# Where an exponential is kept: from SBUF into two PSUM banks, in an attention and expert kernel

## The chip, the cores and the metric

The kernel runs on one core of a Trainium2 chip. The metric is the time of one execution on the device, in microseconds. Before the change it is 1335.91 us, the median of three runs (1334.32 to 1335.96). Another execution was profiled.

## The reference

32 rows of 128 x 1024 numbers pass through two stages, each added to its input.

The first stage is an autocorrelation attention. The row `x`, layer-normed, is Q; the context is K and V. In each of the 1024 channels the correlation of Q and K over the 128 positions is taken through a Fourier transform. The nine largest of the 128 delays are kept, their values go through a softmax, and the output is the sum of V shifted by these delays, with these weights:

```python
corr = ifft(fft(q) * conj(fft(k))).real
w, idx = top_k(corr, 9)
w = softmax(w)
out = sum over i: w[i] * v[min(idx[i] + position, 127)]
```

The second stage is a mixture of 64 experts of rank 16: scores = xn @ Wr.T, the softmax of the 16 largest scores makes the gates, h = xn @ A for all 1024 rank columns, and the output is 2 * ((h * gate) @ B). Matrix products keep nearly full precision: each operand is split into a high and a low part, and three products are added.

## The kernel before

One row is two units `u` of 512 channels (`s` = 0 and 1). The body of the loop treats three rows at a time: attention of row i (`att`), the way back of row i-1 (`back`), the experts of row i-2 (`ffn`). Each engine has its own instruction list, written out by hand; an engine runs its list in order, and semaphores (`wait_ge`, `then_inc`) tie the lists together. Nothing is planned by a scheduler, so the order around the change is the order of the lines.

In one half-row TensorE's list is: transposes of the weights `w` of the previous unit (L414); transposes for the experts (L358); the inverse transform of an older unit (`ze`, `zo`); the two transforms of the weights (WE, then WO, L348 to L350); half of an expert product (`h_group` or `y_half`); the correlation of this unit (L467, into `P_CORR`); the transform KO; the rest of the expert product; then `start_unit` for the next unit: the transform KE of its context and Q of its row.

The PSUM banks: `P_Q` (bank 6) holds Q; `P_KE` and `P_CORR` share bank 7; the third group of `h`, with the 64 expert scores as its last columns, lies in bank 2.

VectorE multiplies `P_Q` by the real part of KE into the SBUF tile `zf` (L802), later adds `qs` to it (L816), and `zf` is the stationary operand of the correlation. GpSimd makes `qs` from a copy of Q that ScalarE swapped by halves. Between these two VectorE instructions lie `res` (L808, waits for a load of `x`) and `we` (L812).

After the correlation comes `choose_delays` on VectorE (L693 to L720): the eight largest per 128 delays (L696), the negated maximum (L699), marking of the eight (L701), the ninth (L705, L709), the product of marks and exponentials with its sum (L714, four instructions), the reciprocal and the scaling (L720). ScalarE makes the exponentials (L583) into `w` between, after the marking. The semaphore `top_step` counts five steps per unit; the fourth is the end of L714. `gates` (L731 to L750) does the same for the 64 expert scores, with the exponential at L569.

GpSimd has tensor operations in SBUF alone: products, sums, and the low parts of the split operands, among them L673 (`ze_lo`) and L675 (`zo_lo`).

The helper `alone` puts a wait ahead of a VectorE instruction in a form with a register count.

Of the kernel before, what the change touches and what calls it, by code (L numbers as in the profile page):

```python
# [31 lines left out]
L = 128  # L32
# [7 lines left out]
EXPERTS, RANK, CHOSEN = 64, 16, 16  # L40
# [8 lines left out]
TAKEN = -3.0e38  # L49
# [49 lines left out]
def build(nc: bass.Bass, x, ctx, a_t, wr_t, b_t, plain_c, split_c, sign_c, out):  # L99
# [6 lines left out]
    with stack:  # L106
# [58 lines left out]
        g_neg = sb("g_neg", [L, 1])  # L165
        g_rest = sb("g_rest", [L, EXPERTS])
        g_mark = sb("g_mark", [L, EXPERTS])
        g_exp = sb("g_exp", [L, EXPERTS])
        gate = sb("gate", [L, EXPERTS])
        g_sum = sb("g_sum", [L, 1])  # L170
        g_inv = sb("g_inv", [L, 1])
# [8 lines left out]
        P_Q = bank[6]  # L180
        P_OUT = (bank[0], bank[2])
        P_KE = P_CORR = bank[7]


        split_flat = split[:, :, :].rearrange("p n l -> p (n l)")
# [58 lines left out]
            sem(n) for n in ("mv1", "mv2", "wt_lo", "t_lo", "zc", "marked8", "w_ready", "x2"))  # L244
        q_real, e_real, o_real = sem("q_real"), sem("e_real"), sem("o_real")
        gates_marked, gated, result = (sem(n) for n in ("gates_marked", "gated", "result"))

        ln1_step, ln2_step, top_step, gate_step = (sem(n) for n in ("ln1_step", "ln2_step", "top_step", "gate_step"))

# [95 lines left out]
        def _(pe):  # L345
# [39 lines left out]
            def start_unit(u):  # L385

                pe.wait_ge(c_hi, u + 1)
                pe.wait_ge(c_lo, u + 1)
                after(pe, marked8, u)
                after(pe, w_exp, u)  # L390
                three(P_KE[:, :], const("even_fwd_v"), pair(c_op), True, True).then_inc(ke_mm, 1)
                pe.wait_ge(q_hi, u + 1)
                pe.wait_ge(q_lo, u + 1)
                after(pe, q_real, u)
                after(pe, q_swapped, u)
                three(P_Q[:, :], const("even_fwd"), pair(q_op), True, True).then_inc(q_mm, 1)

            start_unit(0)
# [88 lines left out]
        def _(act):  # L487
# [31 lines left out]
            def body(m, k, att, back, ffn, more):  # L519
                i = 2 * m + k  # L520
                j = i - 2
                for s in range(2):
                    u = 2 * i + s
                    v = u - 1
                    prev = back if s == 0 else att
                    if att:

                        act.wait_ge(ke_mm, u + 1)
                        after(act, e_real, u - 1)
                        copy(ke_r[0:HALF, s, :], P_KE[0:HALF, :])  # L530
                        copy(ke_r[HALF:L, s, :], P_KE[0:HALF, :]).then_inc(ke_r_out, 1)
                    if prev:
                        act.wait_ge(wt_mm, v + 1)
                        after(act, wo_mm, v)
                        copy(wt_op[0][:, :], P_WT[:, :]).then_inc(wt_hi, 1)
                    if ffn:
                        for h in range(2):
                            act.wait_ge(t_mm, 4 * j + 2 * s + h + 1)
                            if h == 0:

                                if s == 0:
                                    after(act, y_mm, 2 * j)
                                else:
                                    act.wait_ge(h_mm, 3 * (j + 1))
                            copy(t_op[0][:, 4 * h:4 * h + 4, :].rearrange("p c l -> p (c l)"), P_T[h][:, :])\
                                .then_inc(t_hi, 1)
                    if att:
                        act.wait_ge(q_mm, u + 1)
                        after(act, zc, u)
                        swapped(qs, P_Q).then_inc(q_swapped, 1)  # L550

                        after(act, e_terms, u - 1)
                        copy(ke_i[0:HALF, s, :], P_KE[HALF:L, :])
                        nc.scalar.activation(ke_i[HALF:L, s, :], P_KE[HALF:L, :], ACT.Copy, scale=sign[HALF:L, :])\  # L554
                            .then_inc(ke_i_out, 1)
                    if prev:
                        act.wait_ge(we_mm, v + 1)
                        after(act, ze, v)
                        swapped(we_s, P_WE).then_inc(we_swapped, 1)
                        act.wait_ge(wo_mm, v + 1)  # L560
                        after(act, zo, v)
                        swapped(wo_s, P_WO).then_inc(wo_swapped, 1)
                    if att and (s == 0 or more):
                        split_q_hi(u + 1, 1 - s, i + s)
                    for n in jobs_of(m, i, s, 0):
                        stage_hi(n)
                    if ffn and s == 0:
                        act.wait_ge(gates_marked, j + 1)
                        nc.scalar.activation(g_exp[:, :], P_H[2][:, GROUPS[2][1] - GROUPS[2][0] - EXPERTS:  # L569
                                                                 GROUPS[2][1] - GROUPS[2][0]],  # L570
                                             ACT.Exp, bias=g_neg[:, :]).then_inc(gate_exp, 1)
                    if prev:
                        act.wait_ge(ze, v + 1)
                        after(act, out_mm, v)
                        copy(ze_op[0][:, :], we[:, :]).then_inc(ze_hi, 1)
                        act.wait_ge(zo, v + 1)
                        copy(zo_op[0][:, :], wo[:, :]).then_inc(zo_hi, 1)
                    if att and (s == 0 or more):
                        split_c_hi(u + 1, 1 - s, i + s)
                    if att:  # L580
                        act.wait_ge(marked8, u + 1)
                        for t in range(NT):
                            last = nc.scalar.activation(w[:, t, :], P_CORR[:, t * L:(t + 1) * L], ACT.Exp,  # L583
                                                        bias=neg_max[:, t:t + 1])
                        last.then_inc(w_exp, 1)
                    if s == 1 and back:

                        if isinstance(m, int) and i == 1:
                            act.wait_ge(lo_staged, EARLY)
                        act.wait_ge(ln2, i)  # L590
                        after(act, t_mm, 4 * (j + 1))
                        norm(act_in[:, :], res[:, 1 - k, :], 1).then_inc(ln_out, 1)
                    if att:

                        act.wait_ge(ko_mm, u + 1)
                        after(act, o_real, u)
                        after(act, o_terms, u)
                        copy(ko_r[0:HALF, :], P_KO[0:HALF, :])
                        copy(ko_r[HALF:L, :], P_KO[0:HALF, :])
                        copy(ko_i[0:HALF, :], P_KO[HALF:L, :])  # L600
                        nc.scalar.mul(ko_i[HALF:L, :], P_KO[HALF:L, :], -1.0).then_inc(ko_out, 1)
                    for n in jobs_of(m, i, s, 1):
                        stage_hi(n)
# [76 lines left out]
        def _(dve):  # L680
# [11 lines left out]
            def choose_delays(u, corr_):  # L692
# [2 lines left out]
                for t in range(NT):  # L695
                    last = nc.vector.max(top8[:, t, :], corr_[:, t * L:(t + 1) * L])  # L696
                last.then_inc(top_step, 1)
                dve.wait_ge(top_step, 5 * u + 1)
                nc.vector.tensor_scalar(neg_max[:, :], top8[:, :, 0], -1.0, None, ALU.mult)  # L699
                for t in range(NT):  # L700
                    last = nc.vector.match_replace(rest[:, t, :], top8[:, t, :], corr_[:, t * L:(t + 1) * L], TAKEN)  # L701
                last.then_inc(marked8, 1)
# [8 lines left out]
                dve.wait_ge(top_step, 5 * u + 3)  # L711
                dve.wait_ge(w_exp, u + 1)
                for t in range(NT):
                    last = stt(w[:, t, :], rest[:, t, :], TAKEN, w[:, t, :], ALU.is_equal, ALU.mult,  # L714
                               accum_out=w_sum[:, t:t + 1])
                last.then_inc(top_step, 1)
                dve.wait_ge(top_step, 5 * u + 4)
# [11 lines left out]

            def gates(j):  # L730

                at = GROUPS[2][1] - GROUPS[2][0] - EXPERTS
                score = P_H[2][:, at:at + EXPERTS]
                alone(dve, h_mm, 3 * j + 1)
                nc.vector.max(g8a[:, :], score).then_inc(gate_step, 1)
                dve.wait_ge(gate_step, 6 * j + 1)
                nc.vector.tensor_scalar(g_neg[:, :], g8a[:, 0:1], -1.0, None, ALU.mult)
                nc.vector.match_replace(g_rest[:, :], g8a[:, :], score, TAKEN).then_inc(gates_marked, 1)
                alone(dve, gates_marked, j + 1)
                nc.vector.max(g8b[:, :], g_rest[:, :]).then_inc(gate_step, 1)  # L740
                alone(dve, gate_step, 6 * j + 2)
                nc.vector.match_replace(g_mark[:, :], g8b[:, :], g_rest[:, :], TAKEN).then_inc(gate_step, 1)
                dve.wait_ge(gate_step, 6 * j + 3)
                dve.wait_ge(gate_exp, j + 1)
                stt(gate[:, :], g_mark[:, :], TAKEN, g_exp[:, :], ALU.is_equal, ALU.mult, accum_out=g_sum[:, :])\
                    .then_inc(gate_step, 1)
                dve.wait_ge(gate_step, 6 * j + 4)
                nc.vector.reciprocal(g_inv[:, :], g_sum[:, :]).then_inc(gate_step, 1)
# [26 lines left out]
            def body(m, k, att, back, ffn, more):  # L775
                i = 2 * m + k
                j = i - 2
                for s in range(2):
# [20 lines left out]
                    if att:  # L799
                        dve.wait_ge(ke_r_out, u + 1)  # L800
                        dve.wait_ge(q_swapped, u + 1)
                        tt(zf[:, :], P_Q[:, :], ke_r[:, s, :], ALU.mult).then_inc(q_real, 1)  # L802
                    if back:

                        dve.wait_ge(out_mm, z + 1)
# [7 lines left out]
                    if att:  # L813
                        dve.wait_ge(q_real, u + 1)
                        dve.wait_ge(q_terms, u + 1)
                        tt(zf[:, :], zf[:, :], qs[:, :], ALU.add).then_inc(zc, 1)  # L816
                    if prev:
                        after(dve, zo_lo, v)
                        dve.wait_ge(wo_swapped, v + 1)
# [51 lines left out]
```

## Time and profile before

| | |
|---|---|
| median of the runs | 1335.91 us |
| profiled execution, its own time | 1335.79 us |
| its span, first to last instruction | 1334.0 us |
| mean granted TensorE clock | 0.983 |
| TensorE busy | 1231.4 us, 92% |
| VectorE busy | 1090.9 us, 82% |
| ScalarE busy | 980.0 us, 73% |
| GpSimd busy | 826.9 us, 62% |

The engines are PE (TensorE), DVE (VectorE), ACT (ScalarE) and POOL (GpSimd). Rows of the timeline give start, duration and instruction; a time in square brackets is idle time of the engine before it, with the instruction that ended it. A matmul's duration reaches beyond the start of the next, as they are pipelined: for TensorE, distances between starts count. In the first 150 us the kernel also loads and splits the expert weights; from about 184 us on, each row takes 38.85 us.

### The profile page before, as it was taken

Reading aid. Unit: us, or ns where it says so; the run is one execution under the profiler, and the core shown is the slowest. Engines: PE = TensorE matmul, PEld = TensorE weight load, DVE = VectorE, ACT = ScalarE, POOL = GpSimd, SP = SyncE. Lnnn points to the kernel's source line nnn. Section 1 sums busy time; section 2 is a strip of 40 time slices with the busy share of each in tenths; the row PEclk is TensorE's granted clock in tenths of the full one; section 3 lists DMA queues with packets and bytes.
Section 4 is the critical chain, followed back from the end, with each engine's and each line's share of the span. In section 5 each row is a group of like instructions: output and inputs, shape, how many; then the busy total and the mean of one; then the engine's idle time right before and its main releaser. Section 6 shows DMA issues by size and latency. Waiting matters only on the chain.

```text
span 1334.0 us, 24056 instructions
## 1 busy us (share of the span) xinstructions
PE 1231.4 (92%) x6464; PEld 1033.1 (77%) x6464; DVE 1090.9 (82%) x3492; ACT 980.0 (73%) x1762; POOL 826.9 (62%) x774
## 2 busy tenths in 40 slices
PE   3549899999999999999999999999999999999997
PEld 2337788788888878888887888888788888878886
DVE  6788888888888888888888888888888888889842
ACT  6767777777877777787777778777777777787730
POOL 2656576676667667666766766676676667667620
PEclk9769999999999999999999999999999999999999
DMA  6221111101111110111111011111101111110000
GB/s 209 94 87 56 64 61 44 61 26 63 63 63 60 42 63 24 63 63 63 63 40 63 24 63 63 63 63 40 63 24 63 63 63 63 39 63 24 33 32 32
DMA packets 29438, 77.04 MB, mean 58 GB/s; under 512 B 4320, under 2 KB 4448, under 8 KB 29408
## 3 DMA queue, kind: packets, MB, share of 16 engines
q1 hardware_dynamic: 29408, 76.69, 16.9%
q8 instruction: 13, 0.21, 0.1%
q14 instruction: 17, 0.14, 0.0%
HBM read 59.90 MB, written 16.78 MB: 57 GB/s over the span
## 4 chain that ended last, share of the span: by engine, by line
PE 69%; DVE 23%; ACT 3%; issue 3%; DMA 1%; SPq 0%; DVEq 0%; POOL 0%; ACTq 0%; POOLq 0%
PE bank L348 20%; PE bank L350 19%; PE bank L349 19%; DVE w L714 7%; PE bank L358 4%; PE bank L467 4%; DVE rest L701 3%; DVE rest L709 3%; PE bank L414 2%; DVE top L696 2%; DVE next L705 2%; DVE w L720 2%; DVE bt_lo L764 1%; DVE aw_lo L764 1%; DMA res<-x 1%
## 5 line engine op out<-in xcount | busy, mean ns | idle before, releaser
L650 POOL TENSOR_TENSOR qs<-qs,ke_i 128x512 f32<-128x512 f32 x64 | 82.7, 1293 | 276.4 <-ACT ke_i L554 276.4
L348 PE MATMUL bank<-aw_hi,t_hi 128*128 128x288 f32 (+1 forms) x768 | 252.4, 329 | 1.1 <-DVE t_lo L795 1.1
L350 PE MATMUL bank<-aw_hi,t_lo 128*128 128x288 f32 (+1 forms) x768 | 252.5, 329 | 0.0
L349 PE MATMUL bank<-aw_lo,t_hi 128*128 128x288 f32 (+1 forms) x768 | 252.3, 329 | 0.0
L348 PE MATMUL bank<-bt_hi,t_hi 128*128 128x512 f32 x512 | 203.2, 397 | 1.7 <-DVE t_lo L795 1.1
L350 PE MATMUL bank<-bt_hi,t_lo 128*128 128x512 f32 x512 | 203.4, 397 | 0.0
L349 PE MATMUL bank<-bt_lo,t_hi 128*128 128x512 f32 x512 | 203.1, 397 | 0.0
L348 PEld LDWEIGHTS bank<-aw_hi,t_hi 128*128 128x128 f32 x768 | 144.6, 188 | 14.1 <-issue 1.3
L349 PEld LDWEIGHTS bank<-aw_lo,t_hi 128*128 128x128 f32 x768 | 144.6, 188 | 12.9
L350 PEld LDWEIGHTS bank<-aw_hi,t_lo 128*128 128x128 f32 x768 | 144.6, 188 | 11.6
L714 DVE SCALAR_TENSOR_TENSOR w<-rest,w 128x128 f32<-128x128 f32 x256 | 136.9, 587 | 2.2
L583 ACT ACTIVATE w<-bank,neg_max 128x128 f32<-128x128 f32 x256 | 73.2, 369 | 61.9 <-DVE rest L701 61.9
L348 PEld LDWEIGHTS bank<-bt_hi,t_hi 128*128 128x128 f32 x512 | 96.6, 189 | 25.6 <-ACT t_hi L489 1.3
L349 PEld LDWEIGHTS bank<-bt_lo,t_hi 128*128 128x128 f32 x512 | 96.5, 189 | 23.4
L350 PEld LDWEIGHTS bank<-bt_hi,t_lo 128*128 128x128 f32 x512 | 96.5, 188 | 23.3
L656 POOL TENSOR_TENSOR wo_s<-wo_s,ko_i 128x512 f32<-128x512 f32 x64 | 110.5, 1727 | 0.0
L625 POOL TENSOR_SCALAR rstd<-mv 128x1 f32<-128x1 f32 x64 | 12.2, 191 | 156.5 <-DVE mv L690 153.9
L489 ACT ACTIVATE ke_r<-bank 64x512 f32<-64x512 f32 x128 | 75.6, 591 | 39.7 <-PE bank L350 38.8
L489 ACT ACTIVATE ze_hi<-we 128x512 fp32r<-128x512 f32 x64 | 40.4, 631 | 79.8 <-POOL we L661 79.8
L348 PE MATMUL bank<-c_hi,split 128*128 128x512 f32 x128 | 58.7, 459 | 36.4 <-ACT w L583 19.5
L615 POOL TENSOR_TENSOR c_lo<-c,c_hi 128x512 fp32r<-128x512 f32 x64 | 84.0, 1312 | 8.6 <-ACT c_hi L489 5.4
L653 POOL TENSOR_TENSOR we_s<-we_s,ke_i 128x512 f32<-128x512 f32 x64 | 82.8, 1294 | 7.1 <-ACT we_s L489 7.1
(113 smaller groups left out, 3443.4 us busy)
## 6 DMA issues: line engine op xcount, KB each, us to landing
xa<-x SPq DMA_DIRECT2D x32, 512.0 KB, 3.3
c<-ctx SPq DMA_DIRECT2D x64, 256.0 KB, 3.6
res<-x SPq DMA_DIRECT2D x32, 512.0 KB, 3.7
out<-y SPq DMA_DIRECT2D x32, 512.0 KB, 2.9
y<-b_t SPq DMA_DIRECT2D x10, 256.0 KB, 3.1
res<-a_t SPq DMA_DIRECT2D x6, 256.0 KB, 4.3
y<-a_t SPq DMA_DIRECT2D x5, 256.0 KB, 3.2
act_in<-a_t SPq DMA_DIRECT2D x5, 256.0 KB, 4.4
```

What stands on the lines that cost most here:

```text
L348: nc.tensor.matmul(dst, st[0], mv_[0], start=start, stop=False)
L349: nc.tensor.matmul(dst, st[0], mv_[1], start=False, stop=False)
L350: return nc.tensor.matmul(dst, st[1], mv_[0], start=False, stop=stop)
L358: last = nc.tensor.transpose(P_T[h][:, c * L:(c + 1) * L], act_in[:, (4 * h + c) * L:(4 * h + c + 1) * L], ident)
L467: last = nc.tensor.matmul(P_CORR[:, t * L:(t + 1) * L], zf[:, t * L:(t + 1) * L], corr_inv, start=True, stop=True)
L489: return nc.scalar.activation(dst, src, ACT.Copy)
L583: last = nc.scalar.activation(w[:, t, :], P_CORR[:, t * L:(t + 1) * L], ACT.Exp, bias=neg_max[:, t:t + 1])
L615: tt(c_op[1][:, :], c32[:, s, :], c_op[0][:, :].bitcast(fp32), ALU.subtract).then_inc(c_lo, 1)
L650: tt(qs[:, :], qs[:, :], ke_i[:, s, :], ALU.mult).then_inc(q_terms, 1)
L653: tt(we_s[:, :], we_s[:, :], ke_i[:, 1 - s, :], ALU.mult).then_inc(e_terms, 1)
L656: tt(wo_s[:, :], wo_s[:, :], ko_i[:, :], ALU.mult).then_inc(o_terms, 1)
L714: last = stt(w[:, t, :], rest[:, t, :], TAKEN, w[:, t, :], ALU.is_equal, ALU.mult, accum_out=w_sum[:, t:t + 1])
```

## The change

Five edits go together.

1. The exponentials of the delays are written into Q's PSUM bank (`P_EXP` is `P_Q`) instead of the SBUF tile `w`, and L714 reads them there.
2. The product of Q and KE stays in place in `P_Q`; the sum with `qs` reads it there and writes `zf`.
3. The exponentials of the gates go into 64 columns of bank 2 behind the scores (`P_GEXP`), and the product with the marks reads them there. The tile `g_exp` is gone.
4. The negated maxima (`neg_max`, `g_neg`) are made by ScalarE just ahead of the exponentials, not by VectorE; ScalarE waits for the maxima and for its own result.
5. As Q's bank is now in use until the product of marks and exponentials, the matmul of the next Q waits for that (`top_step`, 5u - 1) instead of for the readers of the old Q.

```diff
@@ start_unit, on TensorE @@
-                after(pe, q_real, u)
-                after(pe, q_swapped, u)
+                after(pe, top_step, 5 * u - 1)
                 three(P_Q[:, :], const("even_fwd"), pair(q_op), True, True).then_inc(q_mm, 1)
@@ ScalarE @@
+                        act.wait_ge(gate_step, 6 * j + 1)
+                        nc.scalar.mul(g_neg[:, :], g8a[:, 0:1], -1.0).then_inc(gate_negated, 1)
+                        act.wait_ge(gate_negated, j + 1)
                         act.wait_ge(gates_marked, j + 1)
-                        nc.scalar.activation(g_exp[:, :], P_H[2][:, ...], ACT.Exp, bias=g_neg[:, :]).then_inc(gate_exp, 1)
+                        nc.scalar.activation(P_GEXP, P_SCORE, ACT.Exp, bias=g_neg[:, :]).then_inc(gate_exp, 1)
...
+                        act.wait_ge(top_step, 5 * u + 1)
+                        nc.scalar.mul(neg_max[:, :], top8[:, :, 0], -1.0).then_inc(max_negated, 1)
+                        act.wait_ge(max_negated, u + 1)
                         act.wait_ge(marked8, u + 1)
                         for t in range(NT):
-                            last = nc.scalar.activation(w[:, t, :], P_CORR[:, t * L:(t + 1) * L], ACT.Exp,
-                                                        bias=neg_max[:, t:t + 1])
+                            last = nc.scalar.activation(P_EXP[:, t * L:(t + 1) * L], P_CORR[:, t * L:(t + 1) * L],
+                                                        ACT.Exp, bias=neg_max[:, t:t + 1])
@@ choose_delays, on VectorE @@
-                dve.wait_ge(top_step, 5 * u + 1)
-                nc.vector.tensor_scalar(neg_max[:, :], top8[:, :, 0], -1.0, None, ALU.mult)
+                alone(dve, top_step, 5 * u + 1)
...
-                    last = stt(w[:, t, :], rest[:, t, :], TAKEN, w[:, t, :], ALU.is_equal, ALU.mult,
+                    last = stt(w[:, t, :], rest[:, t, :], TAKEN, P_EXP[:, t * L:(t + 1) * L], ALU.is_equal, ALU.mult,
                                accum_out=w_sum[:, t:t + 1])
@@ gates, on VectorE @@
-                dve.wait_ge(gate_step, 6 * j + 1)
-                nc.vector.tensor_scalar(g_neg[:, :], g8a[:, 0:1], -1.0, None, ALU.mult)
+                alone(dve, gate_step, 6 * j + 1)
...
-                stt(gate[:, :], g_mark[:, :], TAKEN, g_exp[:, :], ALU.is_equal, ALU.mult, accum_out=g_sum[:, :])\
+                stt(gate[:, :], g_mark[:, :], TAKEN, P_GEXP, ALU.is_equal, ALU.mult, accum_out=g_sum[:, :])\
@@ the loop body, on VectorE @@
-                        tt(zf[:, :], P_Q[:, :], ke_r[:, s, :], ALU.mult).then_inc(q_real, 1)
+                        tt(P_Q[:, :], P_Q[:, :], ke_r[:, s, :], ALU.mult).then_inc(q_real, 1)
...
-                        tt(zf[:, :], zf[:, :], qs[:, :], ALU.add).then_inc(zc, 1)
+                        tt(zf[:, :], P_Q[:, :], qs[:, :], ALU.add).then_inc(zc, 1)
```

## Rows read from the trace of the kernel before

**Rows 1.** Busy time by stretch, 630 to 1018.5 us: length, engines (instructions), clock, DMA.
```profile
630.00:1018.50 388.50, 377.03 (x2021) 318.82 (x2020) 331.03 (x1081) 300.17 (x541) 256.79 (x240) 1.00 0.16 54
```
**Rows 2.** Waits: TensorE from 630 to 1018.4 us, then the run: us, times, longest.
```profile
PE bank L414 <- DVE w L720: 11.5, 10, 1.2
...
PE bank L414 <- DVE w L720: 36.6, 33, 2.1
```
**Rows 3.** Timeline, TensorE: Q's matmuls, then transposes at three boundaries.
```profile
647.91 0.39 PE L348 MATMUL bank<-q_hi,split 128*128 128x512 f32 x1
648.38 0.39 PE L350 MATMUL bank<-q_hi,split 128*128 128x512 f32 x1
649.92 0.63 PE L414 MATMUL bank<-plain,w 128*128 128x128 f32 x4 [1.15 <-DVE w L720]
...
183.59 0.63 PE L414 MATMUL bank<-plain,w 128*128 128x128 f32 x4 [0.92 <-DVE w L720]
...
1232.67 0.66 PE L414 MATMUL bank<-plain,w 128*128 128x128 f32 x4 [0.97 <-DVE w L720]
```
**Rows 4.** Timeline, VectorE: parts of the choice of delays, s = 1.
```profile
642.11 0.17 DVE L699 TENSOR_SCALAR neg_max<-top 128x4 f32<-128x4 f32 x1
...
645.62 0.29 DVE L714 SCALAR_TENSOR_TENSOR w<-rest,w 128x128 f32<-128x128 f32 x1
...
645.84 1.37 DVE L714 SCALAR_TENSOR_TENSOR w<-rest,w 128x128 f32<-128x128 f32 x1
...
647.14 1.37 DVE L714 SCALAR_TENSOR_TENSOR w<-rest,w 128x128 f32<-128x128 f32 x1
...
648.44 0.28 DVE L714 SCALAR_TENSOR_TENSOR w<-rest,w 128x128 f32<-128x128 f32 x1
```
**Rows 5.** Timeline, GpSimd, the same stretch.
```profile
645.71 1.34 POOL L673 TENSOR_TENSOR ze_lo<-we,ze_hi 128x512 fp32r<-128x512 f32 x1
647.03 1.34 POOL L675 TENSOR_TENSOR zo_lo<-wo,zo_hi 128x512 fp32r<-128x512 f32 x1
```
**Rows 6.** Single lines of the kernel: count, shortest, median, longest in ns.
```profile
L714 DVE SCALAR_TENSOR_TENSOR w<-rest,w x256: 279/286/1381, 26.7 to 1267.9; 128x128 f32<-128x128 f32 x128
...
L816 DVE TENSOR_TENSOR zf<-zf,qs x64: 682/1263/1322, 17.3 to 1258.7; 128x512 f32<-128x512 f32 x64
...
L812 DVE TENSOR_TENSOR we<-bank,ke_r x64: 682/691/693, 36.2 to 1275.7; 128x512 f32<-128x512 f32 x64
```
**Rows 7.** Groups by line, ScalarE: busy us, mean ns, idle before.
```profile
L569 ACT ACTIVATE g_exp<-bank,g_neg 128x64 f32<-128x64 f32 x32 | 10.1, 315 | 24.8 <-DVE g_rest L738 24.8
```
**Rows 8.** Timeline, ScalarE, from the context's high part to the weights' high part.
```profile
642.46 0.62 ACT L489 ACTIVATE c_hi<-c 128x512 fp32r<-128x512 f32 x1
643.38 1.15 ACT L583 ACTIVATE w<-bank,neg_max 128x128 f32<-128x128 f32 x4 [0.30 <-DVE rest L701]
...
648.19 1.19 ACT L489 ACTIVATE ke_r<-bank 64x512 f32<-64x512 f32 x2 [0.25 <-PE bank L350]
650.58 0.60 ACT L489 ACTIVATE wt_hi<-bank 128x512 fp32r<-128x512 f32 x1 [1.20 <-PE bank L414]
```
**Rows 9.** Timeline: VectorE's load of x and sum, and the correlation, s = 0.
```profile
655.67 0.69 DVE L808 TENSOR_TENSOR res<-res,bank 128x512 f32<-128x512 f32 x1 [1.47 <-DMA res<-x]
...
656.88 1.08 DVE L816 TENSOR_TENSOR zf<-zf,qs 128x512 f32<-128x512 f32 x1
...
660.41 1.05 PE L467 MATMUL bank<-plain,zf 128*128 128x128 f32 x8
```
**Rows 10.** Timeline: the experts' low parts, and WO's first matmul, behind s = 1.
```profile
651.82 1.28 DVE L795 TENSOR_TENSOR t_lo<-bank,t_hi 128x512 fp32r<-128x512 f32 x2
...
653.36 0.39 PE L348 MATMUL bank<-wt_hi,split 128*128 128x512 f32 x1
```
**Rows 11.** Timeline: transposes, weights' low part, WO's first matmul, behind s = 0.
```profile
669.00 0.60 PE L414 MATMUL bank<-plain,w 128*128 128x128 f32 x4
...
670.52 0.64 DVE L790 TENSOR_TENSOR wt_lo<-bank,wt_hi 128x512 fp32r<-128x512 f32 x1
...
672.50 0.47 PE L348 MATMUL bank<-wt_hi,split 128*128 128x512 f32 x1
```
**Rows 12.** Timeline, TensorE: the transposes' longest wait, in the first rows.
```profile
143.67 0.66 PE L414 MATMUL bank<-plain,w 128*128 128x128 f32 x4 [2.12 <-DVE w L720]
```

More of the change, by code:

```diff
@@ L167, in build @@
         g_mark = sb("g_mark", [L, EXPERTS])
-        g_exp = sb("g_exp", [L, EXPERTS])
         gate = sb("gate", [L, EXPERTS])
@@ L182, in build @@
         P_KE = P_CORR = bank[7]
+        P_EXP = P_Q
+        SCORES = GROUPS[2][1] - GROUPS[2][0] - EXPERTS
+        P_SCORE = P_H[2][:, SCORES:SCORES + EXPERTS]
+        P_GEXP = P_H[2][:, SCORES + EXPERTS:SCORES + 2 * EXPERTS]
         split_flat = split[:, :, :].rearrange("p n l -> p (n l)")
@@ L246, in build @@
         gates_marked, gated, result = (sem(n) for n in ("gates_marked", "gated", "result"))
+        max_negated, gate_negated = sem("max_negated"), sem("gate_negated")
         ln1_step, ln2_step, top_step, gate_step = (sem(n) for n in ("ln1_step", "ln2_step", "top_step", "gate_step"))
@@ L567, in body @@
                     if ffn and s == 0:
+                        act.wait_ge(gate_step, 6 * j + 1)
+                        nc.scalar.mul(g_neg[:, :], g8a[:, 0:1], -1.0).then_inc(gate_negated, 1)
+                        act.wait_ge(gate_negated, j + 1)
                         act.wait_ge(gates_marked, j + 1)
-                        nc.scalar.activation(g_exp[:, :], P_H[2][:, GROUPS[2][1] - GROUPS[2][0] - EXPERTS:
-                                                                 GROUPS[2][1] - GROUPS[2][0]],
-                                             ACT.Exp, bias=g_neg[:, :]).then_inc(gate_exp, 1)
+                        nc.scalar.activation(P_GEXP, P_SCORE, ACT.Exp, bias=g_neg[:, :]).then_inc(gate_exp, 1)
                     if prev:
@@ L730, in gates @@
             def gates(j):
-                at = GROUPS[2][1] - GROUPS[2][0] - EXPERTS
-                score = P_H[2][:, at:at + EXPERTS]
                 alone(dve, h_mm, 3 * j + 1)
-                nc.vector.max(g8a[:, :], score).then_inc(gate_step, 1)
-                dve.wait_ge(gate_step, 6 * j + 1)
-                nc.vector.tensor_scalar(g_neg[:, :], g8a[:, 0:1], -1.0, None, ALU.mult)
-                nc.vector.match_replace(g_rest[:, :], g8a[:, :], score, TAKEN).then_inc(gates_marked, 1)
+                nc.vector.max(g8a[:, :], P_SCORE).then_inc(gate_step, 1)
+                alone(dve, gate_step, 6 * j + 1)
+                nc.vector.match_replace(g_rest[:, :], g8a[:, :], P_SCORE, TAKEN).then_inc(gates_marked, 1)
                 alone(dve, gates_marked, j + 1)
```

## The prediction

> **What bounds the kernel now.** I read the busy times by stretch first. In the long even middle of the run TensorE is busy 377.03 of 388.5 us at a granted clock of 1.00, VectorE 331, ScalarE 300, GpSimd 257 [rows 1]. TensorE is the bound, with 1.15 us idle in each 38.85 us row. The waits of TensorE in the same stretch have one entry: ten waits, 11.5 us, all at the transposes of the weights (L414) for the last VectorE step of the choice of delays, `w` L720; over the whole run the same wait is 36.6 us in 33 times [rows 2]. The reader should see that nothing else holds TensorE there, so the most that the middle can give is this wait.
>
> The timeline of TensorE shows where it falls: at the boundary between the second half-row (s = 1) and the next row. Q's last matmul starts at 648.38, the transposes at 649.92; without a wait they would follow after one matmul step, (648.38 - 647.91) / 2 = 0.235, at 648.61. So 1.31 us is lost there. The first such even boundary is at 183.59, the last at 1232.67; at 38.85 us a row that is 28 of them [rows 3].
>
> The timeline of VectorE shows why the choice is late [rows 4]. Four equal L714 instructions stand at its end: an undisturbed one takes 0.28, but two take 1.37. GpSimd runs L673 from 645.71 to 647.05 and L675 from 647.03 to 648.37 [rows 5]; each slow L714 begins inside or at the start of one and ends about 0.15 after it. L714 reads two tensors from SBUF. Over the run it spans 279 to 1381 ns; L816, also with two inputs from SBUF, spans 682 to 1322; L812, of the same 128x512 shape with one input in a PSUM bank, never leaves 682 to 693 in 64 times [rows 6]. My reading: a VectorE instruction with two SBUF inputs stands still while GpSimd runs a tensor operation; with one input in PSUM it does not.
>
> **The change part by part.** The sum is made against the profiled execution, 1335.79 us (span 1334.0), 0.12 below the median 1335.91.
>
> (1) L714 takes the exponentials from Q's bank. The new form has one SBUF input, but no row shows this very instruction with a PSUM input, so its time lies between 0.28 (undisturbed) and 1.37 (blocked) [rows 4]. I take 0.28, because of L812. At the boundary of s = 1 two instructions lose 1.09 each: 2.18 us off the choice.
>
> (2) The negated maxima leave VectorE: -0.17 at most there [rows 4], and near 0, since the next instruction already overlaps it. The transposes could then start 2.2 earlier, at about 647.7 instead of 649.92; TensorE can use 1.31 of it, as it is busy with `y_half`, KE and Q until 648.61. So 0.9 of the gain is thrown away, and that is also the margin against errors in (1): each boundary gains 1.31, and 28 x 1.31 = 36.7 us.
>
> (3) The multiplication on ScalarE is not in the trace. It lies above nothing and near the smallest row, 315 ns for 128x64 [rows 7]; I take 0.31. ScalarE now idles 0.30 before the exponentials, for the marks of L701, and 0.25 before `ke_r` [rows 8]. Queued behind it are the exponentials, `act_in`, `ko`, `ke_r`, `wt_hi`. A start at 643.08, where `c_hi` ends, puts the exponentials some 0.05 late; the 0.25 takes this up. With that cover gone, `wt_hi` would be late by up to 0.31. The gate's multiplication stands before an idle 24.8 / 32 = 0.78 in the mean [rows 7], longer than itself: nothing.
>
> (4) The wait of the next Q. Queued behind it on TensorE are Q and the transposes of the weights; ScalarE waits for them with `wt_hi`, later `qs`. The condition is the end of the last L714, 648.72 now and 646.5 with (1); Q wants to start at 647.91 [rows 3, 4]. 1.4 us of cover: nothing. If (1) fails, Q starts near 648.8 and ends before 649.7, still ahead of the transposes at 649.92. In the first rows, with longer matmuls, it may cost some tenths, three or four times.
>
> (5) Writes into PSUM by ScalarE (exponentials) and VectorE (product in place): the trace has none. The exponentials take 0.29 each now, and end at 644.53, 1.1 before the first L714 [rows 4, 8]. A quicker write gains nothing, as TensorE takes no more than 1.31. On the upper side I allow twice the SBUF row: 4 x 0.29 = 1.15 more, which passes through the ScalarE queue to `wt_hi`, less 0.25: 0.9 late at 28 boundaries, 25 us of the gain. I take equal cost, as L812 shows no dearer access. The product (L802) and the sum (L816) feed the correlation; the sum ends at 657.96, the correlation starts at 660.41 [rows 9]: 2.4 us of cover. That the sum, too, stops waiting for GpSimd (1.08 to about 0.69) shortens nothing on the path, but releases GpSimd and ScalarE earlier. The gate product likewise.
>
> (6) What is late next. `add_up` starts up to 2 us earlier, so the store of `y` and the load of `res` behind it in SP's queue do too; no queue gains an entry, and VectorE waits 1.47 for that load now [rows 9], so this can only help. The second transform of the weights (WO, at 653.36) needs `t_lo`, which ends at 653.10 [rows 10]; it hangs on `wt_hi`, and `wt_hi` waits for `ke_r` until 649.38 [rows 8], 0.77 after the new transposes where it now stands 0.66 after the old. That leaves WO about 0 to 0.1 late. At the other boundary (transposes at 669.00, without a wait) WO starts at 672.50 instead of 672.41, because `wt_lo` starts only at 670.52 [rows 11]; VectorE gets there earlier, 0.09 back. I set these two against each other: 0.
>
> (7) Outside the even stretch: 36.6 - 28 x 1.15 = 4.4 us of the same wait, mostly in the first rows (2.12 at 143.67 [rows 12]), where VectorE also converts weights. Half of it, less the tenths of (4): 2 us, between 0 and 5.
>
> Sum: 36.7 + 2 = 38.7; 1335.8 - 38.7 = 1297.
>
> **The rivals.**
> *The next wait takes a part.* Slow exponentials (5) or a late `wt_hi` make WO wait. For it: `ke_r` to `wt_hi` to `t_lo` to WO has hardly any slack left in (6). Against it: at the other boundary the same chain already runs without a wait at the transposes, and WO starts 3.50 after them, against 3.44 here [rows 10, 11]. Price 0.3 to 0.9 per boundary: 1305 to 1322.
>
> *The change does not do what it says.* L714 with a PSUM input stands still all the same (its other input and its output are in SBUF). For it: no row shows the form. Against it: L812 also writes SBUF and reads one SBUF tensor, and 64 instances between 682 and 693 leave no room for a stall. The Trainium skill speaks against it as well (SBUF — State Buffer, Who interferes with whom: a VectorE instruction with two SBUF inputs contends with a GpSimd instruction that reads SBUF, one with a single SBUF input does not); by that rule, with which L714, L816 and L812 agree, the new form would never stand still and this rival falls. Otherwise only (2) is left, and Q hides in the gap: 28 times 0 to 0.17, 1331 to 1336, taken as 1335.
>
> *Slower.* Place: the exponentials into Q's bank. If each took 1.0 instead of 0.29, the four would push `ke_r` and `wt_hi` by 2.85, of which 0.25 idle and the 1.31 of gain are cover: 1.3 lost at 28 boundaries, 1372. It decides from 0.29 + (0.25 + 1.31) / 4 = 0.68 each. For it: neither ScalarE nor VectorE writes PSUM in the trace. Against it: reads of PSUM by both are even. The Trainium skill speaks against this rival too (ScalarE: Activation LUTs, Step-by-step: what each stage is for: ScalarE's way into PSUM is faster than into SBUF); by that rule it would stay at the forecast. No row here shows it.
>
> **How the numbers follow.** Forecast, 1297: 0.80, its own range 1291 (all of (7), WO's 0.09 gained at every row) to 1303. A part lost to the next wait: 0.10. No effect: 0.05. Slower: 0.05. The range goes below the forecast to 1289, as TensorE has little more to give, and up into the first rival to 1312, the middle of it; that leaves out about 0.17. By 0.2% (2.7 us, about what can be told from no change): faster 0.90, same 0.05, slower 0.05.
>
> **What would show it.** Right: L714 at 0.28 to 0.30 in all 256 instances and L816 at 0.69; no wait at L414 in the middle, rows of about 37.5 us; Q's start unchanged behind KE. Wrong: instances of L714 over 1 us (second rival); a new TensorE wait for `t_lo` or `wt_lo` at WO (first rival), with ScalarE without idle before `ke_r`; exponentials above 0.6 (slower); or a wait of Q's first matmul for L714, which I hold to be covered by 1.4 us.

## The result, and the profile after

The changed kernel takes 1290.08 us (median of 4 runs, 1289.05 to 1290.48) against 1335.78 before; the ratio is 0.966, 95% interval 0.9648 to 0.9672. That is 45.7 us; 38.7 had been forecast. 1290 lies inside the stated range of 1289 to 1312, at its low end, and just below the 1291 to 1303 that the forecast gave for itself. The profiled execution took 1289.05 us, with a span of 1287.2. Line numbers have moved: the product of marks and exponentials is L720 now (L714 before), the scaling of the weights L726 (L720), the sum of Q's product with `qs` L819 (L816), the transposes of the weights L417 (L414), the transforms L352 to L354.

Busy time by engine in the page of the profile of the changed kernel:

```profile
PE 1222.8 (95%) x6464; PEld 1029.3 (80%) x6464; DVE 989.4 (77%) x3396; ACT 988.1 (77%) x1858; POOL 794.7 (62%) x774
```

Its busy times in the same even stretch as [rows 1] (window, then PE, weight load, VectorE, ScalarE, GpSimd, clock, DMA share, GB/s):

```profile
630.00:1018.50 388.50, 388.50 (x2100) 330.67 (x2099) 309.84 (x1101) 311.77 (x590) 257.57 (x249) 1.00 0.17 57
```

TensorE is busy for the whole of the stretch, where 11.5 us were missing. VectorE has lost 21 us there, ScalarE has taken on 12.

The lines of the kernel that the change was about (count, shortest/median/longest in ns); the first two answer to [rows 6], and the last is the gates' product:

```profile
L720 DVE SCALAR_TENSOR_TENSOR w<-rest,bank x256: 281/283/290, 25.3 to 1222.5; 128x128 f32<-128x128 f32 x128
...
L819 DVE TENSOR_TENSOR zf<-bank,qs x64: 678/681/693, 17.5 to 1213.6; 128x512 f32<-128x512 f32 x64
...
L726 DVE TENSOR_TENSOR w<-w,w_inv x64: 691/694/1861, 26.5 to 1223.0; 128x512 f32<-128x512 f32 x64
...
L748 DVE SCALAR_TENSOR_TENSOR gate<-g_mark,bank x32: 220/221/224, 107.7 to 1261.4; 128x64 f32<-128x64 f32 x32
```

Three of the four now have one duration: none of 256, 64 and 32 instances stands still. The fourth is the surprise: the scaling, which reads two SBUF tensors and was always 0.69 us before, now takes up to 1.86. Its line in the kernel before:

```profile
L720 DVE TENSOR_TENSOR w<-w,w_inv x64: 691/691/695, 27.9 to 1268.5; 128x512 f32<-128x512 f32 x64
```

The timeline around one boundary behind s = 1 shows what it meets now (start, duration, instruction): ScalarE's negation and exponentials, GpSimd, VectorE, then ScalarE again and TensorE.

```profile
618.82 0.19 ACT L586 ACTIVATE neg_max<-top 128x4 f32<-128x4 f32 x1
619.61 1.11 ACT L590 ACTIVATE bank<-bank,neg_max 128x128 f32<-128x128 f32 x4 [0.59 <-DVE rest L707]
...
622.79 1.29 POOL L682 TENSOR_TENSOR zo_lo<-wo,zo_hi 128x512 fp32r<-128x512 f32 x1
...
622.42 0.28 DVE L720 SCALAR_TENSOR_TENSOR w<-rest,bank 128x128 f32<-128x128 f32 x1
...
622.96 1.67 DVE L726 TENSOR_TENSOR w<-w,w_inv 128x512 f32<-128x512 f32 x1
...
624.36 1.19 ACT L492 ACTIVATE ke_r<-bank 64x512 f32<-64x512 f32 x2 [0.21 <-PE bank L354]
625.58 0.60 ACT L492 ACTIVATE wt_hi<-bank 128x512 fp32r<-128x512 f32 x1
...
624.55 0.39 PE L354 MATMUL bank<-q_hi,split 128*128 128x512 f32 x1
624.87 0.63 PE L417 MATMUL bank<-plain,w 128*128 128x128 f32 x4
...
628.32 0.39 PE L352 MATMUL bank<-wt_hi,split 128*128 128x512 f32 x1
```

The reader should see three things. The last product ends at 622.70, but the scaling that follows it runs into GpSimd's `zo_lo` (622.79 to 624.08) and ends at 624.63, 0.55 after it: the stall has moved to the next instruction with two SBUF inputs. It ends almost in time: the transposes start 0.32 after Q's last matmul, where 0.235 is the bare step, so some 0.09 is lost here. And WO starts 3.45 after the transposes, as before (3.44 in [rows 3, 10]).

### The profile page after: what moved, and what is told of

The parts are those of the page before. It is cut to its first block, busy times and chain, and to the rows that moved or that the text cites. A ratio compares the mean times of both kernels' runs of the same rounds, so it can differ in the third digit from the quotient of the medians.

```text
span 1287.2 us, 24297 instructions
## 1 busy us (share of the span) xinstructions
PE 1222.8 (95%) x6464; PEld 1029.3 (80%) x6464; DVE 989.4 (77%) x3396; ACT 988.1 (77%) x1858; POOL 794.7 (62%) x774
## 4 chain that ended last, share of the span: by engine, by line
PE 89%; DVE 4%; ACT 4%; issue 1%; DMA 0%; POOL 0%; SPq 0%; ACTq 0%; DVEq 0%; POOLq 0%
PE bank L352 26%; PE bank L354 26%; PE bank L353 26%; PE bank L362 4%; PE bank L470 4%; PE bank L417 2%; DVE bt_lo L767 1%; DVE aw_lo L767 1%; DMA res<-a_t 0%; ACT wo_s L492 0%; ACT qs L492 0%; DVE rest L707 0%; ACT we_s L492 0%; ACT bt_hi L492 0%; ACT bank L590 0%
## 5 line engine op out<-in xcount | busy, mean ns | idle before, releaser
L352 PE MATMUL bank<-aw_hi,t_hi 128*128 128x288 f32 (+1 forms) x768 | 252.5, 329 | 1.1 <-DVE t_lo L798 1.1
L354 PE MATMUL bank<-aw_hi,t_lo 128*128 128x288 f32 (+1 forms) x768 | 252.7, 329 | 0.0
L657 POOL TENSOR_TENSOR qs<-qs,ke_i 128x512 f32<-128x512 f32 x64 | 82.6, 1291 | 270.2 <-ACT ke_i L557 270.2
L352 PE MATMUL bank<-bt_hi,t_hi 128*128 128x512 f32 x512 | 202.6, 396 | 1.4 <-DVE t_lo L798 1.1
L354 PE MATMUL bank<-bt_hi,t_lo 128*128 128x512 f32 x512 | 202.4, 395 | 0.0
L352 PEld LDWEIGHTS bank<-aw_hi,t_hi 128*128 128x128 f32 x768 | 144.7, 188 | 14.1 <-issue 1.3
L354 PEld LDWEIGHTS bank<-aw_hi,t_lo 128*128 128x128 f32 x768 | 144.7, 188 | 11.5
L352 PEld LDWEIGHTS bank<-bt_hi,t_hi 128*128 128x128 f32 x512 | 96.2, 188 | 24.8 <-ACT t_hi L492 1.3
L354 PEld LDWEIGHTS bank<-bt_hi,t_lo 128*128 128x128 f32 x512 | 96.2, 188 | 23.2
L590 ACT ACTIVATE bank<-bank,neg_max 128x128 f32<-128x128 f32 x256 | 71.2, 341 | 48.2 <-DVE rest L707 48.2
L703 DVE MAX8 top<-bank 128x8 f32<-128x128 f32 x256 | 57.0, 285 | 53.0 <-PE bank L470 53.0
L352 PE MATMUL bank<-c_hi,split 128*128 128x512 f32 x128 | 59.1, 462 | 34.9 <-ACT bank L590 18.5
L492 ACT ACTIVATE t_hi<-bank 128x512 fp32r<-128x512 f32 x128 | 69.4, 599 | 23.3 <-PE bank L362 23.2
```

The costliest lines, as they stand in the source:

```text
L352: nc.tensor.matmul(dst, st[0], mv_[0], start=start, stop=False)
L354: return nc.tensor.matmul(dst, st[1], mv_[0], start=False, stop=stop)
L492: return nc.scalar.activation(dst, src, ACT.Copy)
L590: last = nc.scalar.activation(P_EXP[:, t * L:(t + 1) * L], P_CORR[:, t * L:(t + 1) * L], ACT.Exp, bias=neg_max[:, t:t + 1])
L657: tt(qs[:, :], qs[:, :], ke_i[:, s, :], ALU.mult).then_inc(q_terms, 1)
```

## The experiments

The theory: VectorE instructions with two SBUF inputs stand still while GpSimd works, the stalls of L714 were what TensorE waited for in every even row, and edit 1 removes that. The rivals: other edits carry the gain; L714 was slow for reasons of its own. Times are medians. For the even rows I compare the starts of the transposes behind s = 0 over 15 or 16 rows, and for the first rows the mark: the start of the transposes that answers to the one at 143.67 before [rows 12], at 136.84 in the changed kernel. A mark is read from one trace of each kernel.

**Exponentials back in SBUF**, all other edits kept.

```diff
-  nc.scalar.activation(P_EXP[:, t * L:(t + 1) * L], P_CORR[...], ACT.Exp, ...)
+  nc.scalar.activation(w[:, t, :], P_CORR[...], ACT.Exp, ...)
-  stt(w[:, t, :], rest[:, t, :], TAKEN, P_EXP[:, t * L:(t + 1) * L], ...)
+  stt(w[:, t, :], rest[:, t, :], TAKEN, w[:, t, :], ...)
-  after(pe, top_step, 5 * u - 1)
+  after(pe, zc, u)
+  after(pe, q_swapped, u)
```

> The changed kernel with the exponentials of the delays back in the SBUF tile w; L714's product reads two SBUF inputs again, and the next Q waits for the reader of the old one. Theory (the gain of the even stretch is that this product no longer stands still behind GpSimd): two of the four instances at s = 1 take 1.37 us again, TensorE waits about 1.1 us at the transposes in each of 28 rows, rows of about 38.8 us, time 1326 to 1334 (only the first rows keep a part of their gain). Rival (the gain is from the negated maxima on ScalarE, or from the product kept in Q's bank, which relieves GpSimd): at most 1300.

Measured: 1322.08 us (1319.39 to 1322.74), better than the theory's range by 4 and far from the rival's. TensorE's waits from 630 to 1018.4 us (us, times, longest):

```profile
PE bank L418 <- DVE w L727: 8.5, 10, 0.9
```

Three of its products at one boundary, in the timeline of VectorE, and GpSimd's `ze_lo` there:

```profile
600.32 1.08 DVE L721 SCALAR_TENSOR_TENSOR w<-rest,w 128x128 f32<-128x128 f32 x1
601.33 1.37 DVE L721 SCALAR_TENSOR_TENSOR w<-rest,w 128x128 f32<-128x128 f32 x1
602.63 0.28 DVE L721 SCALAR_TENSOR_TENSOR w<-rest,w 128x128 f32<-128x128 f32 x1
...
599.96 1.29 POOL L681 TENSOR_TENSOR ze_lo<-we,ze_hi 128x512 fp32r<-128x512 f32 x1
```

The wait is back in all ten rows, so 32 of the 46 us hang on this one edit. But it is 0.85 per row, not the expected 1.1. With the product kept in Q's bank, GpSimd is no longer held up by the sum (its `wo_s` takes 1.30 us in the median, 1.75 in the kernel before, and 1.75 again in the run below with Q's product back in SBUF). So `ze_lo` starts 0.36 ahead of the first product, not 0.09 behind its start, and the two stalls add up to 1.89 instead of 2.18. Without edit 1 the other four are worth 13.7 us, and on top of it 4.2 (the next run): what the edits are worth does not add up.

**That edit alone**, in the kernel before (exponentials into Q's bank, the product reads them there, the next Q waits).

> The kernel before with one edit: the exponentials of the delays go into Q's bank, the product reads them there, the next Q waits for it. Negated maxima on VectorE, the product of Q and KE in SBUF, the gates as before. Theory: rows of 37.5 to 37.6 us, as in the changed kernel; the first rows keep less of their gain, time 1291 to 1296. Rival (the other edits carry the gain): above 1315.

Measured: 1294.30 us (1292.96 to 1295.13). TensorE has no wait at all between 200 and 1200 us, and is busy for all 388.5 us of the even stretch. Edit 1, with the wait of edit 5 that it needs, makes the even rows; the rest is worth 4.2 us together, and the mark of the first rows, at 141.66, shows it there: 4.8 behind the changed kernel's.

**Half of two GpSimd instructions**, in the kernel before. VectorE's list is untouched; the last 256 columns of both low parts are zero.

```diff
-  tt(ze_op[1][:, :], we[:, :], ze_op[0][:, :].bitcast(fp32), ALU.subtract)
+  tt(ze_op[1][:, 0:256], we[:, 0:256], ze_op[0][:, 0:256].bitcast(fp32), ALU.subtract)
   ... the same for zo_op[1]
```

> The kernel before, nothing changed on VectorE; GpSimd's two instructions L673 and L675 make only the first 256 of the 512 columns of ze_lo and zo_lo, the rest of both is zero. Theory (a VectorE instruction with two SBUF inputs stands still while GpSimd runs an instruction): the two slow instances of L714 shrink with GpSimd's instruction, from 1.37 to about 0.75, the choice ends about 1.2 earlier, TensorE's wait of 1.15 per row nearly goes, time 1296 to 1304. Rival (L714's time is its own, by its accumulated output or its place in the sequence): two instances of 1.37 remain, 1333 to 1337.

Measured: 1301.64 us (1300.68 to 1302.16). The line of the products, whose longest of 256 answers to the 1381 of [rows 6]:

```profile
L716 DVE SCALAR_TENSOR_TENSOR w<-rest,w x256: 277/290/829, 26.9 to 1235.0; 128x128 f32<-128x128 f32 x128
```

GpSimd's two instructions in its timeline:

```profile
630.23 0.79 POOL L675 TENSOR_TENSOR ze_lo<-we,ze_hi 128x256 fp32r<-128x256 f32 x1
630.98 0.78 POOL L677 TENSOR_TENSOR zo_lo<-wo,zo_hi 128x256 fp32r<-128x256 f32 x1
```

A VectorE instruction shrinks when a GpSimd instruction does, by the same 0.55 (1.38 to 0.83, and 1.34 to 0.79). The time lies in the theory's range, and the rival of L714's own slowness falls.

**Both negations back on VectorE**, the rest of the change kept.

> The changed kernel with both negated maxima back on VectorE. Theory: the scaling of the weights, which stands still until GpSimd's zo_lo is through (L726, 1.67 us), ends at the same time whether VectorE comes 0.1 to 0.3 sooner or later, so the even rows stay at 37.5 us; the first rows lose about 1.2 (a negation of 1.18 us stood on their path) to 2.5: 1291 to 1293. Rival (the choice of delays is still on the path of every row): 0.1 to 0.3 per row more, 1294 to 1300.

Measured: 1290.94 us (1290.55 to 1292.20), at the theory's edge, and 0.9 above the changed kernel, too little to tell the two apart (the intervals of their ratios overlap). The even rows have stayed, 37.55 us. The first rows' mark is at 137.72, 0.9 late, where one negation takes up to 0.95 us (1.18 in the kernel before). Moving the maxima is worth at most that 1 us.

**Q's product back in SBUF** (`zf`, L805 and L819).

```diff
-  tt(P_Q[:, :], P_Q[:, :], ke_r[:, s, :], ALU.mult)
+  tt(zf[:, :], P_Q[:, :], ke_r[:, s, :], ALU.mult)
-  tt(zf[:, :], P_Q[:, :], qs[:, :], ALU.add)
+  tt(zf[:, :], zf[:, :], qs[:, :], ALU.add)
```

> The changed kernel with the product of Q and KE written to the SBUF tile zf, and its sum with qs read there, as before. Theory (TensorE is full in the even rows; this edit shortens the sum, 1.26 to 0.68, only where VectorE is on the path): even rows stay at 37.5 us, the first rows lose 0.6 in each of about four units, 1291 to 1293. Rival (the edit also gains in the even rows, since GpSimd's chain comes 0.45 earlier in each half-row and the scaling of the weights now waits for GpSimd): 0.3 to 0.45 per row more, 1298 to 1303.

Measured: 1294.22 us (1292.25 to 1294.33), 1.2 above the theory's range; two of the five runs lie inside it. The even rows are 37.52 us, to 0.01 those of the changed kernel, so the rival falls; but the mark of the first rows is at 140.68, 3.8 late. The sum takes 1.31 in the median again. In the first rows VectorE is on the path: in the chain that ended last, its instructions make 50 of the first 137 us, in this run and in the changed kernel, and TensorE's 8.

**Gates' exponentials back in SBUF.**

> The changed kernel with the exponentials of the gates back in an SBUF tile; the product of the gates takes up to 0.60 us again instead of 0.22, once a row, ahead of VectorE's wait for the correlation. Theory: covered, no change, 1289 to 1291. Rival (VectorE before the choice of s = 0 is on the path): 0.2 to 0.4 per row, 1296 to 1302.

Measured: 1290.09 us (1289.02 to 1290.82). As the theory had it: the gates' product takes 0.64 us in the median and up to 1.32 again, and TensorE's waits behind it, 1.6 us in the whole run, are those of the changed kernel.

**Exponentials in another bank**: bank 5, that of the weights' transposes, so that Q need not wait for the choice.

```diff
-  P_EXP = P_Q
+  P_EXP = P_WT
-  after(pe, top_step, 5 * u - 1)
+  after(pe, zc, u)
+  after(pe, q_swapped, u)
```

> The changed kernel with the exponentials in the bank of the weights' transposes (bank 5); the next Q no longer waits for the choice. The scaling stays in SBUF. Theory: in the even rows Q never waited, so 37.5 us stay; the first rows gain the four waits of Q, 1.6 us, or a part: 1288 to 1290. Rival (Q's wait costs even rows too): 1285 or less.

Measured: 1289.72 us (1288.98 to 1290.94), not to be told from the changed kernel. Q's new wait, four times in the first rows and 1.6 us in sum in the changed kernel's trace, is covered there too. So the gain needs neither Q's bank nor the wait of edit 5; it came with either of the two PSUM banks.

**Scaling out of PSUM**, with the product left in Q's bank, which Q then waits for:

```diff
-  stt(w[:, t, :], rest[:, t, :], TAKEN, P_EXP[:, t * L:(t + 1) * L], ...)
+  stt(P_EXP[:, t * L:(t + 1) * L], rest[:, t, :], TAKEN, P_EXP[:, t * L:(t + 1) * L], ...)
-  tt(w[:, :, :], w[:, :, :], w_inv..., ALU.mult)
+  tt(w[:, :, :], P_EXP[:, :]..., w_inv..., ALU.mult)
-  after(pe, top_step, 5 * u - 1)
+  after(pe, w_ready, u)
```

> The changed kernel with the product of marks and exponentials left in Q's bank, so that the scaling of the weights reads one PSUM and one SBUF input; the next Q waits for the scaling. Theory: the scaling takes 0.69 us in all 64 instances instead of 0.69 to 1.86, the weights are ready 1 us earlier at s = 1, TensorE gains only the 0.08 us per row that the transposes start late (2 us), and the first rows lose, as three matmuls of Q stand between the scaling and the transposes there (up to 1.3 us in some six units): 1288 to 1295. Rival (the scaling's stall is still paid in full by each row): 1265 or less.

Measured: 1292.55 us (1291.26 to 1294.18), in the theory's range; the rival falls. Q waits for the scaling 6 times, 8.0 us in sum, up to 2.0, all before the even rows:

```profile
PE bank L352 <- DVE w L726: 8.0, 6, 2.0
```

**The same in bank 5**, where Q waits for nothing of it.

> The changed kernel with exponentials and product in the bank of the weights' transposes (bank 5) instead of Q's, the scaling reading them there, and no wait of Q for the choice. Theory: the scaling does not stand still, 2 us in the even rows as in the run beside it, and the first rows also gain the four waits of Q for the product (1.6 us) and stalls of the scaling of 0.8 to 0.95 us in two or three units: 1284 to 1288. Rival (these waits and stalls are covered): 1290.

Measured: 1289.58 us (1289.27 to 1290.28), above the theory's range and equal to the changed kernel, as the rival had it. The scaling indeed never stands still (mean 691 ns), and the transposes behind s = 1 start at the bare step. The even rows are 37.53 us all the same. The reason stands in its timeline (TensorE, ScalarE):

```profile
625.26 0.60 PE L418 MATMUL bank<-plain,w 128*128 128x128 f32 x4
...
628.72 0.47 PE L352 MATMUL bank<-wt_hi,split 128*128 128x512 f32 x1
...
624.84 1.20 ACT L493 ACTIVATE ke_r<-bank 64x512 f32<-64x512 f32 x2 [0.20 <-PE bank L354]
626.06 0.60 ACT L493 ACTIVATE wt_hi<-bank 128x512 fp32r<-128x512 f32 x1
```

`wt_hi` stands behind `ke_r` in ScalarE's list and starts at 626.06, so `t_lo` and WO come no sooner: WO starts 0.30 after the last matmul of WE (628.42), where the bare step is 0.235. That gives back the 0.07 that the transposes had won. The next limit is the chain `ke_r`, `wt_hi`, `t_lo`, and it lies within 0.1 us of the last one.

**VectorE made later**, by three more maxima of 0.22 us in the choice of delays, and then by one of about 0.7.

```diff
+  for t in range(3):
+      nc.vector.max(spare[:, 0, t, :], rest[:, t, :])
```

> The changed kernel with three more maxima of 0.22 us each on VectorE in the choice of delays, whose results nobody reads. Theory (the scaling of the weights ends with GpSimd's zo_lo plus 0.55, whenever VectorE comes within 0.98 before): even rows stay at 37.5 us, the first rows lose 0.66 in some six units, 1292 to 1295. Rival (the choice bounds each row by VectorE's own time): 0.6 per row, 1306 to 1309.

> The changed kernel with VectorE later in the choice of delays by about the same 0.6 us as in the run with three more maxima, but by one instruction (one maximum over 512 columns, which nobody reads) instead of three. In that run the rows alternated: 37.6 us, and 38.35 where VectorE comes round the end of the loop's body. Theory A (a VectorE that comes later to the loop's end pays for it there, whatever made it late): rows alternate again, 1300 to 1304. Theory B (the added instructions themselves, their number in the body, make the step at the loop's end slow): no alternation, only the first rows' 0.6 in some six units and up to 0.1 per row, 1292 to 1297.

Measured: 1302.60 us (1302.12 to 1303.76) and 1295.90 us (1295.12 to 1296.36). The first run lies between its theory and its rival, the second in the range of theory B. The first theory misses, and only half of it was wrong. Behind s = 1 it holds: in the second run the scaling starts 0.68 later against the transposes than in the changed kernel (1.23 ahead of them instead of 1.91), is shorter by 0.7 to 0.8, and the transposes are not late. Behind s = 0 there is no GpSimd instruction to absorb the lateness; it goes through the statistics to `wt_lo` and costs WO 0.15 to 0.2, 37.7 us a row.

The three short instructions cost more than the one long one, by 6.7 us. Every second row is long: the one with a VectorE gap where the loop's body begins anew. VectorE in the run with three maxima:

```profile
631.72 1.40 DVE L765 SCALAR_TENSOR_TENSOR y<-bank,out_scale,res 128x512 f32<-128x512 f32 x2
634.18 0.69 DVE L796 TENSOR_TENSOR wt_lo<-bank,wt_hi 128x512 fp32r<-128x512 f32 x1 [1.07 <-ACT wt_hi L493]
```

The trace names `wt_hi`, but that had ended at 633.39; 0.8 us later is not its doing. With one added instruction there is no such gap, so lateness by itself is not the cause. The profile has a candidate: the queue that loads instructions (packets, MB, share). First the run with three maxima, then the changed kernel, to which the run with one added instruction is equal:

```profile
q14 instruction: 78, 0.63, 0.2%
...
q14 instruction: 17, 0.14, 0.0%
```

Between 300 and 1060 us, ten rounds of the body, there are 50 such packets of 8 KB in the run with three maxima and none in the other two. So code is loaded again in every round of that run, and one packet moves between 632 and 633 us, just ahead of the gap. That VectorE waits for its own code there fits, and is not shown: the views do not say which engine a packet is for.

No version is measurably better than the changed kernel.

## Why the prediction was right, and where it was not

*What bounds the kernel*: right. TensorE's one wait is gone. From the first even boundary behind s = 1 to the last, 27 rows, a row went from 38.855 to 37.528 us.

*(1), the product from Q's bank*: right, 0.28 in each of 256 instances. By the rule of the Trainium skill (SBUF — State Buffer, Who interferes with whom) a VectorE instruction with one SBUF input does not contend with GpSimd, and the trace agrees, with 281 to 290 ns.

*(2), the choice ends 2.2 earlier, and TensorE uses 1.31 of it*: the sum was right, 28 x 1.33 = 37.2 instead of 36.7, but the step was not. The products do end 2.2 earlier, the choice only 1.2. The instruction behind L714, the scaling, has two SBUF inputs too, and was undisturbed before only because GpSimd had finished by then. Brought forward by 2.2, it falls into `zo_lo` and gives 1.0 back. Of the margin of 0.9 nothing was left: the transposes come 0.09 late, and gain 1.21 and not 1.31. That it is no more is luck; when GpSimd ends `zo_lo` had not been reckoned.

*(3), the multiplication on ScalarE*: 0.19 instead of 0.31, hidden in the even rows as forecast. *(4), Q's wait*: none in the even rows; 1.6 us in four of the first, as forecast, and by the run in bank 5 without effect on the time.

*(5), writes into PSUM*: the feared end did not come. ScalarE's exponentials take 1.11 for four instead of 1.15. By the Trainium skill (ScalarE: Activation LUTs, Step-by-step: what each stage is for) ScalarE's way into PSUM is faster than into SBUF; these rows agree, by 3%. That the shorter sum "shortens nothing on the path" holds for the even rows and fails for the first: putting it back puts the mark 3.8 us later.

*(6), what is late next*: right in size, and in part in place. At the other boundary WO starts 3.40 behind the transposes instead of 3.50: the forecast 0.09 came back as 0.1, and with the 1.21 makes the 1.3 of the row. The loss of 0.09 that cancels it comes from the scaling, not from the chain of `ke_r`; that chain stands right behind, as the run with the scaling in bank 5 shows.

*(7), outside the even stretch*: the term that was mis-sized, 2 (0 to 5). Of the 46.8 us between the spans of the two profiles, 1334.0 and 1287.2, 9.6 lie outside the 28 boundaries: 6.8 up to the mark, 1.0 in the row behind it, 0.4 in the last row and 1.4 after it. By the medians it is 45.7 - 37.2 = 8.5. The mark tells the edits apart: 143.67 before, 141.66 with edit 1 alone, 136.84 with all; taking back the sum puts it 3.8 later. The negations and the gates (0.9 and 0.5) are not to be told from the spread: kernels with the changed kernel's time have it from 136.5 to 137.3. The step that failed: I had counted half of TensorE's waits at the transposes, as in the even rows, but in the first rows VectorE is on the path. In the chain that ended last it makes 58 of the first 137 us before and 50 after the change, so the stalls taken off its sums count there.

The 1.4 at the end are TensorE's clock, and not a gain of the change. Busy times and granted clock (the last number but two) in a stretch of 8 us near the end, in the kernel before:

```profile
1318.00:1326.00 8.00, 8.00 (x30) 6.34 (x30) 0.75 (x1) 0.00 (x0) 0.00 (x0) 0.81 0.00 0
```

A stretch of the same length near the end of the changed kernel:

```profile
1271.20:1279.20 8.00, 7.26 (x31) 5.93 (x32) 1.94 (x3) 0.36 (x1) 0.00 (x0) 1.00 0.00 0
```

Before, some matmuls of the last row step by 0.43 instead of 0.23, the lower of the two levels (1.2 GHz instead of 2.4); after, none does. In both kernels TensorE had idled 0.78 and 1.07 us just ahead of it. The same drop, behind the same idle times, is in three profiles of changed versions: with Q's product back in SBUF (0.81), with the scaling out of Q's bank and with the exponentials in bank 5 (0.84 each); the last has the changed kernel's time. Why the clock falls in one execution and not in another is open, and so is how many of the executions behind the medians it touched.

The two rivals with a loss did not come about, nor did the one without effect: no product over 290 ns, no exponential over 0.36 us, no wait of TensorE in the even stretch.

## What to carry to other kernels

A VectorE duration that varies for one shape can be a stall inside the duration: lay GpSimd's timeline beside it, and see whether the instruction has two inputs in SBUF. Here, one of them moved to PSUM made it constant. When such a stall is taken off a chain, ask of every instruction behind it what it will now run beside, as the stall may only move on. And sum the first rows by their own bound: what is covered in the even rows may be on the path there. Before a gain at the end of a run is put down to a change, look at the granted clock there.

## What the runs showed of the hardware

With VectorE's output in PSUM an instruction took longer than with the output in SBUF. With the product left in a bank (the run with the scaling in bank 5), one instruction takes 321 ns and its accumulator read 140, against 284 and 83 with the output in SBUF. It writes over its own input there; what a write into another bank costs was not tried:

```profile
L721 DVE SCALAR_TENSOR_TENSOR bank<-rest,bank 128x128 f32<-128x128 f32 x256 | 66.7, 321 | 2.2
...
L721 DVE DVE_READ_ACCUMULATOR bank<-rest,bank 128x1 f32 x256 | 35.8, 140 | 0.0
```

The product of Q and KE, 512 columns without an accumulator and in place too, went from 692 to 699 only.
